# Moving the weights' scan and the denominators ahead of v in a fused adaLN block, with the second block and GpSimd's list reordered

### Which function is being tuned?

```python
h = layernorm(x) * (1 + ca) + sa
q, k, v = split(rms(h) @ w_qkv.T, 3)        # 256 features each
q, k = rms(q), rms(k)
w = exp(k)
y = sigmoid(q) * (cumsum(w * v) / (cumsum(w) + 1e-6))   # cumsum over the tokens
u, g = split(y @ w_swiglu.T, 2)             # 1024 each
x = x + ga * (h + (u * silu(g)) @ w_out.T)
h = layernorm(x) * (1 + cb) + sb
x = x + gb * ((silu(h @ w_gate.T) * (h @ w_up.T)) @ w_down.T)
```

### Which lines change?

- For chunks 1 to 3 the scan of exp(k) (`sum_weights`) is a step of its own, which no longer waits for v; it writes to `k_sum`, another tile, and the denominators (1+exp(-q)) * scan are made right behind it into the tile of q, instead of into a PSUM bank.
- ScalarE makes the reciprocal's guess (`recip_guess`) in the same stay of the logarithm table as the RMS factors and exponentials; the second stay, four or three tiles later, is gone, with its two table loads.
- `newton` becomes `den_by_guess` (a product, made early) and `finish_y` (made at tile 4, in block 0 at tile 5; before at tile 5 and 6).
- In block 1 the RMS scaling of chunk 2 (`scale_by_rms`) on VectorE stands at tile 1, before at tile 3; its normalisation is at tile 2 of block 0, before at tile 7, and its rstd is made by ScalarE in the logarithm stay, before by GpSimd.
- GpSimd: the gate of FFN is made there (before on VectorE); `modulate(2)` comes ahead of `residual(0)`; six of the eight `fold_gate(FFN)` products wait for chunk 2's RMS scaling, and two splits of FFN weights stand ahead of `residual(1)`.
- TensorE: the sums of squares of a chunk are issued at the end of the tile before the scan block, and the transposes of h and x2 ahead of the older tile's output product; some high and low parts of hidden tiles change their place in the lists of ScalarE and VectorE.

```diff
@@ -496,23 +503,24 @@
             for t in range(NB * J):
                 b, j = divmod(t, J)
                 hidden_tile(t)
-                if b in SCAN_IN and j == (2 if b == 0 else 0):
+                if b == 0 and j == 2:
                     sums(SCAN_IN[b])
+                if b in PROJECT_IN and j == 4:
+                    transit_h(PROJECT_IN[b])
+                if b in PROJECT_IN and j == 5 and BLOCKS[b - 1][0] == MIX:
+                    transit_x(BLOCKS[b - 1][1])
                 if t >= LAG:
                     down_tile(t - LAG)
+                if j == J - 1 and b + 1 in SCAN_IN:
+                    sums(SCAN_IN[b + 1])
                 if b in SCAN_IN:
                     if j == (3 if b == 0 else 1):
                         project_v(SCAN_IN[b])
                 elif j == 0 and b - 1 in SCAN_IN and b > 1:
                     transit_x(BLOCKS[b - 2][1])
                 elif b in PROJECT_IN:
-                    c = PROJECT_IN[b]
-                    if j == 4:
-                        transit_h(c)
...
+
+            def rms_factors(c):
+
+                for f in range(2):
+                    act.wait_ge(sum_full, KD * c + f + 1)
+                    nc.scalar.activation(tr_ps[f][:, :], tr_ps[f][:, :], ACT.Ln, scale=1.0 / D, bias=eps_col[:, :]).then_inc(sum_free, 1)
+                    act.wait_ge(sum_free, KD * c + f + 1)
+                    nc.scalar.activation(tr_ps[f][:, :], tr_ps[f][:, :], ACT.Exp, scale=-0.5).then_inc((rk_ok, rq_ok)[f], 1)
 
...
                     act.wait_ge(den_ok, KD * c + f + 1)
-                    nc.scalar.activation(k_fm[:, f, :], den_bank(c, f)[:, :], ACT.Ln).then_inc(ln_ok, 1)
+                    nc.scalar.activation(k_sum_of(c, f), den_of(c, f), ACT.Ln).then_inc(ln_ok, 1)
                     act.wait_ge(ln_ok, KD * c + f + 1)
-                    nc.scalar.activation(k_fm[:, f, :], k_fm[:, f, :], ACT.Exp, scale=-1.0).then_inc(guess_ok, 1)
+                    nc.scalar.activation(k_sum_of(c, f), k_sum_of(c, f), ACT.Exp, scale=-1.0).then_inc(guess_ok, 1)
 
             def y_high(c):
                 if c >= 2:
...
                     if j == 1:
                         for n in range(5, J):
                             split_down_hi(MIX, n)
                     if j == 3:
                         act.wait_ge(ffn_in, 48)
-                    if j in (3, 4, 7):
-                        split_up_hi(FFN, (3, 4, 7).index(j))
+                    if j in (3, 4, 5):
+                        split_up_hi(FFN, j - 3)
                 if b in SCAN_IN:
                     c = SCAN_IN[b]
                     if j == (2 if b == 0 else 0):
                         nc.scalar.preload_act_table_set(LN_EXP)
-                        rms_factor(c, 0)
-                        rms_factor(c, 1)
+                        if b == 0:
+                            hi_tile(1)
+                        rms_factors(c)
                         hi_tile(t)
                         exp_k(c)
                         exp_q(c)
+                        if b == 0:
+                            token_rstd(2)
+                        recip_guess(c)
                         nc.scalar.preload_act_table_set(SILU)
                     if j == (5 if b == 0 else 4):
-                        hi_tile(t)
-                        nc.scalar.preload_act_table_set(LN_EXP)
-                        recip_guess(c)
-                        nc.scalar.preload_act_table_set(SILU)
-                    if j == (6 if b == 0 else 5):
                         y_high(c)
                 if j == 1 and b - 1 in SCAN_IN and b >= 2:
...
@@ -873,13 +883,19 @@
                 dve.wait_ge(v_full, n)
                 nc.vector.scalar_tensor_tensor(out=v_fm[:, f, :], in0=v_bank(c, f)[:, :], scalar=-1.0, in1=k_fm[:, f, :],
                                                op0=ALU.mult, op1=ALU.mult).then_inc(v_used, 1)
-                dve.wait_ge(v_used, n)
-                link(nc.vector.tensor_tensor_scan(k_fm[:, f, :], one_col[:, :].to_broadcast([P, CH]), k_fm[:, f, :],
+                if c == 0:
+                    dve.wait_ge(v_used, n)
+
+            def sum_weights(c, f):
+
+                dve.wait_ge(w_ok, KD * c + f + 1)
+                link(nc.vector.tensor_tensor_scan(k_sum_of(c, f), one_col[:, :].to_broadcast([P, CH]), k_fm[:, f, :],
                                                   carry[:, 0, f:f + 1], ALU.mult, ALU.add))
-                later(nc.vector.tensor_copy(carry[:, 0, f:f + 1], k_fm[:, f, CH - 1:CH]))
+                later(nc.vector.tensor_copy(carry[:, 0, f:f + 1], k_sum_of(c, f)[:, CH - 1:CH]))
 
             def numerator(c, f):
...
                 settle()
-                nc.vector.scalar_tensor_tensor(out=den_bank(c, f)[:, :], in0=q_fm[:, f, :], scalar=1.0, in1=k_fm[:, f, :],
+                nc.vector.scalar_tensor_tensor(out=den_of(c, f), in0=q_fm[:, f, :], scalar=1.0, in1=k_sum_of(c, f),
                                                op0=ALU.add, op1=ALU.mult).then_inc(den_ok, 1)
 
-            def newton(c, f):
-
-                bank = den_bank(c, f)[:, :]
+            def den_by_guess(c, f):
+
                 dve.wait_ge(guess_ok, KD * c + f + 1)
-                link(nc.vector.tensor_tensor(bank, bank, k_fm[:, f, :], ALU.mult))
+                dve.wait_ge(v_used, KD * c + f + 1)
+                later(nc.vector.tensor_tensor(y_bank(c, f)[:, :], den_of(c, f), k_sum_of(c, f), ALU.mult))
+
+            def finish_y(c, f):
+
+                settle()
                 dve.wait_ge(ng_ok, KD * c + f + 1)
+                bank = y_bank(c, f)[:, :]
                 nc.vector.scalar_tensor_tensor(out=bank, in0=bank, scalar=-2.0, in1=v_fm[:, f, :],
                                                op0=ALU.add, op1=ALU.mult).then_inc(y_ok, 1)
...
@@ -1014,54 +1038,58 @@
             nc.vector.tensor_scalar(cols[:, 1, :], col_sb[:, KD:2 * KD], 1.0, None, ALU.add).then_inc(cols_ok, 1)
             for t in range(NB * J + 1):
                 b, j = divmod(t, J)
+                if b >= 1 and j == 2 and b not in SCAN_IN:
+                    take_out(b - 1)
                 if t >= 1 and not split_early(t - 1):
                     lo_tile(t - 1)
-                if b >= 1 and j == 2:
-                    take_out(b - 1)
                 if t == 0:
+                    ln1_stats(2)
                     sum_of_squares("k", 1)
-                if b in SCAN_IN and j == (6 if b == 0 else 5):
-                    newton(SCAN_IN[b], 0)
-                    newton(SCAN_IN[b], 1)
+                if b in SCAN_IN and j == (3 if b == 0 else 1):
+                    if b > 0:
+                        take_out(b - 1)
+                    weigh(SCAN_IN[b], 0)
+                    weigh(SCAN_IN[b], 1)
+                    if b == 0:
+                        den_by_guess(1, 0)
                 if t < NB * J:
                     mul_tile(t)
                 if b == NB:
                     break
                 if t == 0:
                     sum_of_squares("q", 1)
...
-                                norm(what, c, f)
-                    if t == 2:
-                        lo_tile(t)
-                    if b == 0 and j in (3, 4):
-                        weigh(1, j - 3)
-                        lo_tile(t)
-                        numerator(1, j - 3)
-                    if b > 0 and j == 2:
-                        weigh(c, 0)
+                        norm("k", c, 0)
+                        norm("k", c, 1)
+                        norm("q", c, 0)
+                        if b == 0:
+                            lo_tile(t)
+                        sum_weights(c, 0)
+                        norm("q", c, 1)
+                        denominator(c, 0)
+                        sum_weights(c, 1)
+                        denominator(c, 1)
+                        if b > 0:
+                            lo_tile(t)
+                    if b == 0 and j == 2:
+                        ln1_normalise(2)
+                    if b == 0 and j == 3:
+                        den_by_guess(c, 1)
+                    if b == 0 and j in (4, 5):
+                        numerator(1, j - 4)
+                    if b > 0 and j in (2, 3):
+                        numerator(c, j - 2)
...
-                        denominator(c, 0)
-                        denominator(c, 1)
-                    if j == (6 if b == 0 else 5):
+                        den_by_guess(c, 0)
+                        den_by_guess(c, 1)
+                    if j == (5 if b == 0 else 4):
+                        finish_y(c, 0)
+                        finish_y(c, 1)
                         y_low(c, 0)
                         y_low(c, 1)
-                if b == 0 and j == J - 1:
-                    ln1_normalise(2)
                 if b > 0 and j == J - 1 and b + 1 in PROJECT_IN:
                     ln1_stats(PROJECT_IN[b + 1])
...
@@ -1071,7 +1099,7 @@
                 if b in PROJECT_IN:
                     if j == 0 and b > 1:
```

(94 more changed lines are left out.)

### What did one profiled run look like?

One profiled execution on the slowest core, in us unless ns is written; L12 is line 12 of the kernel. 1 busy time (PEld: TensorE's weight loads), 2 busy tenths in 40 slices (PEclk: granted clock), 3 DMA queues, 4 the chain that ended last, 5 costly groups with the idle time before them and its releaser, 6 DMA issues.

```text
span 365.9 us, 4871 instructions
## 1 busy us (share of the span) xinstructions
PE 338.3 (92%) x1828; PEld 288.6 (79%) x1828; DVE 223.4 (61%) x403; ACT 179.8 (49%) x331; POOL 98.0 (27%) x97
## 2 busy tenths in 40 slices
PE   5997999969959999997999999997999999999996
PEld 4866878848747887885878888786888888888885
DVE  4898677994895646879563354879263346334333
ACT  4799785566325666272543467264333223252321
POOL 1572793048999210021614000021000001000000
PEclk9998999989998999998999999998999999999999
DMA  7992000000000000000010000000010000001001
GB/s 275 399 418 87 0 2 0 0 2 1 1 2 1 0 2 0 0 2 0 2 58 0 2 1 0 2 0 2 0 57 2 0 2 1 0 3 57 2 0 57
DMA packets 6487, 13.15 MB, mean 36 GB/s; under 512 B 576, under 2 KB 4672, under 8 KB 5952
## 3 DMA queue, kind: packets, MB, share of 16 engines
q1 hardware_dynamic: 6176, 12.32, 8.9%
q10 hardware_dynamic: 288, 0.52, 0.4%
HBM read 10.75 MB, written 2.10 MB: 35 GB/s over the span
## 4 chain that ended last, share of the span: by engine, by line
PE 52%; DVE 24%; ACT 13%; issue 5%; POOL 3%; DMA 1%; DVEq 0%; ACTq 0%; POOLq 0%
PE out_ps L459 5%; PE out_ps L460 5%; PE out_ps L461 5%; PE up_ps L437 5%; PE up_ps L442 5%; PE up_ps L438 5%; PE gate_ps L438 5%; PE gate_ps L437 5%; PE gate_ps L442 5%; DVE up_ps L944 3%; DVE hid_lo L949 3%; DVE v_fm L883 2%; DVE tok L922 2%; DVE x_tok L823 2%; DVE hs_tok L830 2%
## 5 line engine op out<-in xcount | busy, mean ns | idle before, releaser
L944 DVE TENSOR_TENSOR up_ps<-up_ps,silu 128x512 f32<-128x512 f32 x64 | 44.5, 696 | 70.0 <-PE up_ps L442 62.1
L665 ACT ACTIVATE hid_hi<-up_ps 128x512 fp32r<-128x512 f32 x64 | 38.2, 597 | 80.5 <-DVE up_ps L944 80.5
L659 ACT ACTIVATE silu<-gate_ps 128x512 f32<-128x512 f32 x64 | 38.2, 597 | 53.5 <-PE gate_ps L442 53.3
L949 DVE TENSOR_TENSOR hid_lo<-up_ps,hid_hi 128x512 fp32r<-128x512 f32 x64 | 43.9, 685 | 33.4 <-ACT hid_hi L665 33.3
L459 PE MATMUL out_ps<-mix_down_hi,hid_hi 128*128 128x256 f32 x128 | 36.4, 284 | 1.9 <-DVE tok L922 1.9
L459 PE MATMUL out_ps<-ffn_down_hi,hid_hi 128*128 128x256 f32 x128 | 36.7, 287 | 1.4 <-DVE tok L922 1.4
L1150 POOL TENSOR_TENSOR v_fm<-v_fm,k_fm 128x512 f32<-128x512 f32 x8 | 10.3, 1312 | 100.4 <-ACT k_fm L598 100.4
L460 PE MATMUL out_ps<-ffn_down_lo,hid_hi 128*128 128x256 f32 x128 | 36.7, 287 | 0.0
L461 PE MATMUL out_ps<-ffn_down_hi,hid_lo 128*128 128x256 f32 x128 | 36.5, 285 | 0.0
L460 PE MATMUL out_ps<-mix_down_lo,hid_hi 128*128 128x256 f32 x128 | 36.3, 284 | 0.0
L461 PE MATMUL out_ps<-mix_down_hi,hid_lo 128*128 128x256 f32 x128 | 36.2, 283 | 0.0
(11 more groups left out here) (200 smaller groups left out, 787.9 us busy)
## 6 DMA issues: line engine op xcount, KB each, us to landing
ffn_up_raw<-wffn_up SPq DMA_DIRECT2D x2, 1024.0 KB, 16.9
out<-tok SPq DMA_DIRECT2D x8, 256.0 KB, 2.3
tok<-x SPq DMA_DIRECT2D x3, 512.0 KB, 21.5
mix_up_raw<-wmix_up SPq DMA_DIRECT2D x1, 1536.0 KB, 11.5
ffn_down_raw<-wffn_down SPq DMA_DIRECT2D x1, 1024.0 KB, 19.9
wqkv_raw<-wqkv SPq DMA_DIRECT2D x3, 256.0 KB, 6.0
mix_down_raw<-wmix_out SPq DMA_DIRECT2D x1, 768.0 KB, 12.8
wmod<-wmod SPq DMA_DIRECT2D x1, 768.0 KB, 14.1
```

What stands on the lines that cost most here:

```text
L659: nc.scalar.activation(silu[:, t % 2, :], gate_ps[t % 2][:, :], ACT.Silu).then_inc(silu_ok, 1)
L665: nc.scalar.activation(hid_hi[:, t % HS_SLOTS, :], up_ps[t % 2][:, :], ACT.Copy).then_inc(hid_hi_ok, 1)
L944: nc.vector.tensor_tensor(up_ps[t % 2][:, :], up_ps[t % 2][:, :], silu[:, t % 2, :], ALU.mult).then_inc(hid_ok, 1)
L949: nc.vector.tensor_tensor(hid_lo[:, s, :], up_ps[t % 2][:, :], hid_hi[:, s, :].bitcast(f32), ALU.subtract).then_inc(hid_lo_ok, 1)
```

### What were the times without the change?

| | before |
|---|---|
| median of 3 runs | 366.49 us (366.4 to 368.37) |
| the profiled execution | 367.74 us, span 365.9 us |
| TensorE busy | 338.3 us (92% of the span) |
| VectorE busy | 223.4 us (61%) |
| ScalarE busy | 179.8 us (49%) |
| GpSimd busy | 98.0 us (27%) |
| mean granted TensorE clock | 0.977 |
| the chain that ended last | PE 52%, DVE 24%, ACT 13%, issue 5%, POOL 3% |

### What happened to the run time?

| | before | after |
|---|---|---|
| median of 4 runs | 366.56 us (366.4 to 368.37) | 346.29 us (346.23 to 346.67) |
| span of the profiled execution | 365.9 us | 344.5 us |
| TensorE busy | 338.3 us (92%) | 331.4 us (96%) |
| mean granted clock | 0.977 | 0.994 |

What follows compares the result with a forecast made beforehand. TensorE sets the time where dense; only its waits (about 15 us) and slow clock (5 us) could be won. Terms 3.5 + 4 + 2 + 3.5, less 1 to 2, made 11 to 12 us: 355 us, range 349 to 362.

Steps and rivals of the forecast that it cites:

- the one term for the slow clock and the waits for the output banks: Last term of the sum: 3.5 us to be won from TensorE's slow clock and its output waits together.
- The upper bound: Whole kernel: about 20 us could be won at most, about 15 of TensorE's waits and 5 of its clock.
- the 1 to 2 that the prediction took off: Deduction of 1 to 2 us from the sum of gains, leaving 11 to 12 us.
- Block 1: Scaling moved ahead, six GpSimd folds held behind it: 3 to 4 of 5.2 idle us back, and a little clock.
- Blocks 2 and 4: Ends of both blocks: early guess and denominators end y a tile sooner, about 2 us and 1 us of clock each.
- The longer stay: ScalarE's single logarithm-table stay, four activations longer than the first one was, may hold silu: about 0.5 us a block.
- The 369 us given for a slower kernel: Slower case, 0.06: longer table stay holds silu and low parts 3 to 4 us in three scan blocks, early scans crowd VectorE.
- the crowding of VectorE: Part of the slower case: early scans crowd VectorE and help eat the gain; no size of its own.
- The turn from block 0 to 1: FFN gate leaves VectorE and y ends sooner: about 2 us of TensorE's 3.0 us wait for y's high part.
- The clock: Slow clock put at 5 us in all; booked within 3.5 us of clock and output waits together.

### Why was the prediction wrong: the mechanisms were right, the terms of the sum too small?

The prediction was 355 us (349 to 362) and named the right places; the kernel came to 346.29 us, 20.3 us faster, where 11 to 12 had been forecast. The step that failed is the sizing of the sum. Every gain in it was booked below what came, and worst the one term for the slow clock and the waits for the output banks: 3.5 us booked, 9.9 measured.

**The main cause.** VectorE, which works its list in order, stood at four places in front of something late: at the turn from block 0 to block 1, in block 1, and at the ends of blocks 2 and 4. Behind it in its list stood y at the first place, and at the others the low parts of the hidden tiles (VectorE's last step on a tile, which TensorE needs before it writes that tile's bank again). TensorE waited for them and then ran at half clock. The change took away the cause at each place. TensorE's waits from the first hidden tile on were 17.0 us (8.7 for low parts, 3.3 for output banks, 3.0 for y, 1.5 for scaled tiles, 0.5 for transposed ones) and are 1.7 us; the same matmuls were busy for 338.3 us and are for 331.4, which is the half clock that went at these four places. The last two waits, in the view of before:

```profile
PE tr_ps L330 <- DVE hs_tok L830: 1.5, 1, 1.5
PE tr_ps L356 <- ACT x_fm L636: 0.5, 1, 0.5
```

**The upper bound and the sum.** The prediction put what could be won at 20 us, 15 of waits and 5 of clock; the span fell by 21.4 us. The waits were sized well. The clock gave 6.9 us and not 5, as the bound left out the half clock behind the wait for y, which the profile of before shows in two stretches at 0.98 and 0.94:

```profile
60.00:80.00 20.00, 17.02 (x97) 14.46 (x95) 18.92 (x35) 10.05 (x16) 4.16 (x4) 0.98 0.00 1
80.00:100.00 20.00, 19.24 (x101) 16.25 (x102) 13.52 (x28) 10.40 (x24) 16.01 (x16) 0.94 0.00 1
```

Then only a part of the bound was booked, 13 us. For the same terms came: 5.2 us of idle time in block 1 (booked 3.5), 5.0 at the ends of blocks 2 and 4 (booked 4), 3.0 at the turn from block 0 to 1 (booked 2), and 9.9 for clock and output banks (booked 3.5), the clock's 6.9 and 3.0 of the 3.3 us of output waits. Together that is 23.1 us; the 1.7 that the span did not keep lie within the 1 to 2 that the prediction took off.

**Block 1** was booked with 3 to 4 us and a little clock, and gave 9.6 (10.5 without 0.9 us of work that moved into it). The reason given was right: VectorE's operations from SBUF to SBUF were slow because GpSimd worked beside them. With the scaling put back in its old place and GpSimd free to work, four scalings took 6.5 us and the kernel 351.95 us; with GpSimd held still and the scaling in the same old place, they took 1.13 us and the kernel 346.31 us. So 5.6 us are GpSimd's. One such scaling took 0.345 us alone and 1.3 to 2.6 us beside GpSimd, and then ended 0.15 us behind the end of a GpSimd instruction. The Trainium skill says in "SBUF — State Buffer", section "SBUF: two separate sides", that GpSimd shares a pair of SBUF ports with those VectorE operations that run in a two-port mode or have two SBUF inputs, and that whichever starts first holds the pair for its whole instruction. The trace agrees, with these ends. What the sum left out are costs in other tiles of the block: 2.1 us at tile 0, at half clock behind the late y (6.29 us, now 4.18), and 1.0 us at tile 2, behind the late output (5.17, now 4.18). The rest of the block's gain, 1.8 us, was not tested by a run of its own, and neither was the new order of TensorE's own list.

**Blocks 2 and 4** were booked with 3 us each and gave 5.3 and 5.5, of which 0.9 each is work that moved into the block ahead. Before the change TensorE waited 2.5 us at the end of each, and about 3.4 us around the wait's end and behind it ran at 0.50. The prediction took back 2 us of the wait and a little over half of the clock. Two runs show parts of it. Putting back the second stay of the logarithm table, with y finished a tile later, brings back a wait of 1.4 us at full clock, 1.3 us a block. Putting the scan and denominators back behind v as well, with VectorE's old order around them, makes the wait 3.3 us and brings the clock down, another 4.6 us a block, of which 1.4 are a wait for the output banks at tile 2. So the early scan and the order around it count for more than the saved table loads; which of the two it is stays open, and together they cost 5.9 us a block, more than the 4.5 that the change had gained there.

**The longer stay** was charged with 0.5 us a block and as the way to a slower kernel. The guess (the reciprocal's first value) and VectorE's early scans lengthened it: ScalarE made no silu for 12.3 us in block 2, and 9.4 before. With the guess taken out of it tile 3 took 4.36 us instead of 4.73, so the charge was 0.4 us a block, about as booked; the rest of the stay did not reach TensorE. The 369 us given for a slower kernel do not follow from the terms beside them: 9 to 12 us against a gain of 11 to 12 make about 364 to 367 us, and the crowding of VectorE had no size.

**The turn from block 0 to 1** was booked with 2 us of the 3.0 that TensorE waited for y. All 3.0 came back, and the half clock behind. The gate's move off VectorE is a part: put back, it made TensorE wait 1.94 us, and tile 7 of block 0 1.8 us longer.

**The clock** was booked with a part of 3.5 us, mixed with the output banks; the busy time shows 6.9 us. TensorE fell to half clock at waits of 2.5, 2.6 and 3.2 us before the change, four times, and the sum took only about half of that back. With a wait of 3.9 us put in by idle operations of VectorE, a tile got 5.7 us longer; with one of 1.7 us it got 2.0 us longer, at full clock.

### What carries over to other kernels?

When the trace shows what makes a wait, and a change takes that away with time to spare, book the whole wait and the slow clock that the trace shows behind it, and look in the following tiles for more of it, rather than a share out of caution. Look at the operation ahead of the late one in its engine's list: here the late low part was quick, and what stood in front of it was slow for GpSimd's sake or waited for another engine. An order in which a second engine stands still can be worth more than its lost time: here a hold of 3.5 us on GpSimd made the kernel 5.6 us shorter.

### What did the runs show of the hardware?

The clock did not fall at every wait. At those of 0.26, 1.4, 1.72 and 1.94 us the profiles show 1.00; at those of 2.5, 2.6, 3.1, 3.2, 3.3 and 3.9 us they show 3 to 4 us at 0.50, which cost about 1.8 us at the wait that idle operations of VectorE made. The length of the wait alone does not settle it: a wait of 1.7 us ahead of the first hidden tile came with half clock in seven of the eight profiles (mean 0.72 between 34 and 40 us) and with full clock in the eighth, that of the kernel with the gate back on VectorE.

GpSimd's work slowed only some of VectorE's operations. The scaling from SBUF to SBUF went from 0.345 to 1.3 us and more; subtractions with one input from PSUM took 0.68 us beside GpSimd's busiest stretch, as everywhere.
